# The rounded part of the inner values of a feed-forward layer: written by a second ScalarE pass instead of a VectorE cast

## The chip, the cores and the metric

The kernel runs on one core of a Trainium2 chip. The metric is the device time of one execution in microseconds (us); where several runs were made, their median. The engines are called by their names or as the profile has them: PE is TensorE (PEld its weight loads), DVE is VectorE, ACT is ScalarE, POOL is GpSimd, SP is SyncE.

## The reference

One transformer layer in float32 over 16 sequences of 512 tokens with 256 features: attention with 8 heads, then a feed-forward part with 1024 inner values. The part that the change touches is the last line but one.

```python
x = L0_attn_h_t                                   # (16, 512, 256)
x = x + attention(layernorm(x))                   # 8 heads, softmax(q k / sqrt(160)) v, W_O
h = relu(layernorm(x) @ quantize(W1).T + b1)      # (16, 512, 1024), weights -1, 0, 1
x = x + h @ quantize(W2).T + b2
```

## The kernel before

All work is written out by hand for five engines, each with its own queue of instructions. The engines meet at semaphores (`then_inc`, `wait_ge`). The kernel goes through **steps** s = -2 to 17. A step holds the attention of sequence s, the projections of sequence s + 1, the output and second normalization of s - 1 and the feed-forward part of s - 2. The steps from 2 to 13 are a loop over pairs of steps; the others are unrolled. Step 15 has no projections, step 16 no attention, step 17 only the feed-forward part.

A step is cut into 32 **slots** (h, t): 8 heads by 4 segments of 128 tokens. In each slot TensorE makes a tile of scores in one of two banks `ST` (lines 859 and 860), which ScalarE turns into exponentials `E` (line 491). The scores of a slot wait for the exponential of two slots before. TensorE also makes a tile for the row maxima in one of two banks `MX` (line 872), which VectorE reduces (`rowmax`, line 671), and every fourth slot the product with the values (bank `U`, line 885). GpSimd adds the exponentials (`esum`, line 436).

To these slots two lists of tasks are tied, each list with one bank of its own. List A (bank `GA`): X0, X1 transpose the normalized input, K makes the keys (five ScalarE activations, lines 516 and 521, then VectorE's `cq`, `KA`, `KB`), Q0 to Q7 the queries of a head (ScalarE lines 545 and 546, then a VectorE subtraction, line 747, which frees the bank), S the `const` terms (line 930, read at line 742), R0 and R1 the shifts by the row maximum (four ScalarE copies, line 535). List F (bank `GF`): H0 to H7 make the inner values, 128 of the 1024 at a time, in the slots (0,0), (0,2), (1,0) and so on to (3,2); O0, O1 the attention output; T0, T1 transposes; Y0 to Y3 the second product, for 128 tokens each (lines 971 and 972). For scale: H1 and K lie in the slots (0,2) and (0,3), Q0 and H3 in (1,2), S in (2,0), Q1 in (2,1), H5 in (2,2), R1 in (2,3), Q2 in (3,1).

The second product wants its inner values in two parts, `hh` (rounded to the matmul's format) and `hl` (the rest). An H task therefore goes: TensorE fills the bank (lines 964 and 965, `gf_full`); ScalarE applies bias and relu and writes one of three buffers, named in the trace `ob`, `xT`, `xT` (line 561), which frees the bank (`gf_free`); VectorE casts the buffer to `hh` (line 765, `hh_done`); GpSimd, or VectorE itself in the last two steps, subtracts (lines 441 and 769, `hl_done`). ScalarE writes a buffer only after the subtraction that last read it. H0 and H1 use the same buffer, `ob`. VectorE takes up its part of a task some half slots later than the task's own slot (`LAG`). GpSimd takes its part at the end of the task's slot, behind the sums. In the last two steps the H tasks alternate between `GF` and `GA`.

Of the kernel before, what the change touches and what calls it, by code (L numbers as in the profile page):

```python
# [25 lines left out]
ACT = mybir.ActivationFunctionType  # L26
# [61 lines left out]
def layer_kernel(nc, x, W_DQ, b_DQ, W_UQ, b_UQ, W_DKV, b_DKV, W_UK, b_UK, W_UV, b_UV, W_QR, b_QR, W_KR, b_KR,  # L88
# [8 lines left out]
    NF = F // P  # L97
# [11 lines left out]
    with ctx:  # L109
        def sb(name, shape, dt=F32):  # L110
            return ctx.enter_context(nc.sbuf_tensor(name, shape, dt))

        def sem(name):
            return ctx.enter_context(nc.semaphore(name))
# [19 lines left out]
        b1col = sb("b1col", [P, NF])  # L134
# [28 lines left out]
        hh = sb("hh", [P, NF, S], F32R)  # L163
# [52 lines left out]
        gf_full = sem("gf_full")  # L216
        gf_free = sem("gf_free")
# [25 lines left out]
        yln_done = sem("yln_done")  # L243
        x2b_done = sem("x2b_done")
        yh_done = sem("yh_done")
        hh_done = sem("hh_done")
        hl_done = sem("hl_done")
        o_sent = [sem(f"o_sent{i}") for i in range(2)]

        def wait(eng, s, value):  # L250

            if isinstance(value, int) and value <= 0:
                return
            eng.wait_ge(s, value)
# [8 lines left out]
        def f_index(st, task):  # L263
            mine = [t for t in TASKS_F.values() if st.has_f(t)].index(task)
            return mine if not st.full and st.s == 1 else (st.s - 2) * len(TASKS_F) + 4 + mine
# [13 lines left out]
        def f_bank(st, n):  # L279

            return GF if st.full or st.sm or n % 2 == 0 else GA
# [11 lines left out]
        def hidden_order(st):  # L293

            return (0, 0, 1, 2, 0, 1, 2, 0) if st.full or st.qk else (1, 2, 0, 1, 2, 0, 1, 2)

        def hidden(st, f):
            return (hf, xT[:, 0, :], xT[:, 1, :])[hidden_order(st)[f]]  # L300

        def hidden_before(st, f):

            order = hidden_order(st)
            return max([g + 1 for g in range(f) if order[g] == order[f]], default=0)
# [84 lines left out]
        @block.gpsimd  # L390
        def _(pool):
            g = nc.gpsimd
            g.memset(ident[:, :], 0.0).then_inc(cst, 1)
            g.memset(headmask[:, :], 0.0).then_inc(cst, 1)
            pool.wait_ge(cst, 2)
            g.affine_select(out=ident[:, :], in_=ident[:, :], compare_op=ALU.not_equal, fill=1.0, base=0,
                            pattern=[[-1, P]], channel_multiplier=1).then_inc(cst, 1)
            g.affine_select(out=headmask[:, :], in_=headmask[:, :], compare_op=ALU.not_equal, fill=1.0, base=-W,
                            pattern=[[-1, G]], channel_multiplier=1).then_inc(cst, 1)

            g.memset(ones32[:, :], 1.0).then_inc(o_sent[0], 16)
            g.memset(neghalf[:, :], -0.5).then_inc(o_sent[1], 16)
            g.memset(ones128, 1.0).then_inc(cst, 1)
            g.memset(negmagic, -MAGIC).then_inc(cst, 1)
            g.memset(shift[:, :, :].bitcast(F32), 0.0).then_inc(cst, 1)
            pool.wait_ge(cst, 7)

            def step(st):
                s = st.s
                for h in range(SLOTS):  # L410
                    for t in range(SEGS):
                        if st.out and (h, t) == AT["add b_attn"]:

                            pool.wait_ge(xr_in, s * 16)
                            g.tensor_tensor(x2[1 - st.par][:, :, :], x2[1 - st.par][:, :, :],
                                            battn[:, None, :].broadcast_to([P, NT, D]), ALU.add).then_inc(xb_done, 1)
                        if st.ln and (h, t) == AT["ln pow"]:
                            pool.wait_ge(ve_done, s + 3)
                            g.tensor_tensor(rstd[:, 0, :], vareps[:, 0, :], neghalf[:, :], ALU.pow).then_inc(rs_done, 1)
                        if st.out and (h, t) == AT["ln2 pow"]:  # L420
                            pool.wait_ge(ve2_done, s)
                            g.tensor_tensor(rstd[:, 1, :], vareps[:, 1, :], neghalf[:, :], ALU.pow).then_inc(rs2_done, 1)
                        if st.out and (h, t) == AT["add b2"]:
                            pool.wait_ge(yln_done, s)
                            g.tensor_tensor(x2[1 - st.par][:, :, :], x2[1 - st.par][:, :, :],
                                            b2row[:, None, :].broadcast_to([P, NT, D]), ALU.add).then_inc(x2b_done, 1)
                        if st.sm and t >= 1:

                            pool.wait_ge(e_done, s * H * NT + h * NT + t + 1)
                            if t == 1 and h % G == 0:  # L430

                                wait(pool, l_full, s * NG + h // G)
                            if t > 1:
                                pool.wait_ge(es_done, s * 3 * H + 3 * h + t - 1)
                            first = E[:, h, 0, :] if t == 1 else esum[:, h % G, :]
                            g.tensor_tensor(esum[:, h % G, :], first, E[:, h, t, :], ALU.add).then_inc(es_done, 1)  # L436
                        task = TASKS_F.get((h, t), "")
                        if st.ffn and st.sm and task.startswith("H"):
                            f = int(task[1])
                            pool.wait_ge(hh_done, (s - 2) * NF + f + 1)  # L440
                            g.tensor_tensor(hl[:, f, :], hidden(st, f), hh[:, f, :], ALU.subtract).then_inc(hl_done, 1)  # L441
            steps(pool, step)

        @block.scalar
        def _(act):
            a = nc.scalar
# [101 lines left out]
            def act_f_task(st, task, n):  # L548
                kind, fbank = task[0], f_bank(st, n)
                if kind == "T":  # L550
                    act.wait_ge(gf_full, n + 1)
                    a.activation(yh[:, int(task[1]), :], fbank[:, :], ACT.Copy).then_inc(yh_done, 1)
                elif kind == "H":
                    f = int(task[1])
                    act.wait_ge(gf_full, n + 1)
                    if hidden_before(st, f):
                        act.wait_ge(hl_done, (st.s - 2) * NF + hidden_before(st, f))
                    if f == hidden_order(st).index(0):
                        for i in range(2):
                            act.wait_ge(o_sent[i], 8 * NT * (st.s - 2) + 16)  # L560
                    a.activation(hidden(st, f), fbank[:, :], ACT.Relu, bias=b1col[:, f:f + 1]).then_inc(gf_free, 1)

            steps(act, step, q_weights)

# [1 line left out]
        def _(dve):  # L566
            v = nc.vector
# [182 lines left out]
            def dve_f_task(st, task, n):  # L750
                kind, fbank = task[0], f_bank(st, n)
                if kind == "O":
                    i = int(task[1])
                    dve.wait_ge(gf_full, n + 1)
                    dve.wait_ge(xb_done, st.s)
                    two = x2[1 - st.par][:, 2 * i:2 * i + 2, :].rearrange("p t d -> p (t d)")
                    v.tensor_tensor(two, fbank[:, :], two, ALU.add).then_inc(gf_free, 1)
                elif kind == "T":
                    k = int(task[1])
                    dve.wait_ge(yh_done, (st.s - 1) * KD + k + 1)  # L760
                    v.tensor_tensor(yl[:, k, :], fbank[:, :], yh[:, k, :], ALU.subtract).then_inc(gf_free, 1)
                elif kind == "H":
                    f = int(task[1])
                    dve.wait_ge(gf_free, n + 1)
                    v.tensor_copy(hh[:, f, :], hidden(st, f)).then_inc(hh_done, 1)  # L765
                    if not st.sm:

                        dve.wait_ge(hh_done, (st.s - 2) * NF + f + 1)
                        v.tensor_tensor(hl[:, f, :], hidden(st, f), hh[:, f, :], ALU.subtract).then_inc(hl_done, 1)  # L769
                elif kind == "Y":  # L770
                    i = int(task[1])
                    dve.wait_ge(gf_full, n + 1)
                    if i == 0:
                        dve.wait_ge(x2b_done, st.s - 1)
                    if i == 0:
                        dve.wait_ge(hl_done, (st.s - 1) * NF)
                    if i >= 2:
                        dve.wait_ge(o_sent[i % 2], 8 * NT * (st.s - 2) + 32)
                    v.tensor_tensor(ob[:, i % 2, :], fbank[:, 0:D], x2[st.par][:, i, :], ALU.add).then_inc(gf_free, 1)  # L779
# [222 lines left out]
```

## Time and profile before

| | |
|---|---|
| three runs, median | 1138.34 us (1137.16 to 1146.83) |
| the profiled execution, its span | 1140.2 us |
| TensorE busy | 1034.1 us, 91% |
| VectorE busy | 914.5 us, 80% |
| GpSimd busy | 746.7 us, 65% |
| ScalarE busy | 672.2 us, 59% |

The span is that of one profiled execution, from its first to its last instruction. Busy time of TensorE is modelled at the ends of its matmuls, so a busy TensorE need not be at its peak. In the single rows of the trace the first number is the start and the second the duration, both in us; "128x512 f32" is partitions by elements; the brackets at the end hold how long the engine had been idle and what ended that.

### The profile page before, as it was taken

The numbers are of one execution on the slowest core, as the hardware profiler recorded it, in microseconds if no ns is written. First come the engines' busy times: TensorE is split into PE (matmuls) and PEld (weight loads), VectorE is DVE, ScalarE is ACT, GpSimd is POOL, SyncE is SP. The second block draws the span as 40 slices with busy tenths as digits, with TensorE's granted clock in tenths as the row PEclk, the third lists the DMA queues.
The fourth block names the chain that finished last, engine by engine and source line by source line (L and its number), as shares of the span: only waits on it lengthen the run. The fifth ranks groups of instructions, "written<-read, shape, count | busy, mean of one in ns | idle before, by whom it ended". The sixth has DMA issues, their size and how long they took to land.

```text
span 1140.2 us, 18852 instructions
## 1 busy us (share of the span) xinstructions
PE 1034.1 (91%) x5424; PEld 672.4 (59%) x5424; DVE 914.5 (80%) x1690; ACT 672.2 (59%) x1203; POOL 746.7 (65%) x573
## 2 busy tenths in 40 slices
PE   4778889999999999999999998999999999999877
PEld 3454445656656565665656565665656566665556
DVE  4869787888898887889888888988888887886563
ACT  4376647575575746566574656657565755755311
POOL 0046667768686776867677676768667786769710
PEclk9788899999999999999999999999999999999998
DMA  6010001010100101010100101010010100010100
GB/s 178 1 38 1 19 1 38 10 47 6 51 0 14 41 14 42 5 51 0 37 19 14 41 9 47 0 37 18 14 42 10 46 5 33 1 37 1 38 15 23
DMA packets 31051, 29.82 MB, mean 26 GB/s; under 512 B 3728, under 2 KB 30640, under 8 KB 30992
## 3 DMA queue, kind: packets, MB, share of 16 engines
q1 hardware_dynamic: 30992, 29.19, 8.1%
q8 instruction: 17, 0.28, 0.1%
q14 instruction: 42, 0.34, 0.1%
HBM read 20.79 MB, written 8.39 MB: 26 GB/s over the span
## 4 chain that ended last, share of the span: by engine, by line
PE 55%; DVE 24%; issue 12%; ACT 6%; DVEq 1%; DMA 0%; SPq 0%; POOL 0%; ACTq 0%
PE bST L859 7%; DVE rowmax L671 7%; PE bU L885 7%; PE bMX L872 7%; PE bST L860 6%; PE bGF L954 5%; PE bGF L972 4%; PE bGF L971 4%; DVE QA L747 3%; PE bGA L920 3%; PE bL L894 2%; PE bGF L964 2%; DVE un L696 2%; PE bGF L965 2%; PE bGA L926 2%
## 5 line engine op out<-in xcount | busy, mean ns | idle before, releaser
L491 ACT ACTIVATE E<-bST 128x512 f32<-128x512 f32 x512 | 300.6, 596 | 287.9 <-PE bST L860 284.5
L671 DVE TENSOR_REDUCE rowmax<-bMX 128x1 f32<-128x512 f32 x512 | 340.2, 674 | 88.1 <-PE bMX L872 70.2
L436 POOL TENSOR_TENSOR esum<-esum,E 128x512 f32<-128x512 f32 x256 | 336.0, 1312 | 44.2 <-ACT E L491 30.6
L872 PE MATMUL bMX<-KA,QA 128*128 128x512 f32 x512 | 229.9, 449 | 26.1 <-DVE rowmax L671 25.3
L859 PE MATMUL bST<-QA,KA 128*128 128x512 f32 x512 | 227.8, 445 | 17.5 <-ACT E L491 17.5
L436 POOL TENSOR_TENSOR esum<-E 128x512 f32<-128x512 f32 x128 | 164.4, 1285 | 100.4 <-ACT E L491 82.8
L860 PE MATMUL bST<-QB,KB 68*128 68x512 f32 x512 | 205.2, 401 | 0.0
L859 PEld LDWEIGHTS bST<-QA,KA 128*128 128x128 f32 x512 | 98.2, 192 | 149.7 <-ACT E L491 103.4
L872 PEld LDWEIGHTS bMX<-KA,QA 128*128 128x128 f32 x512 | 99.9, 195 | 75.8 <-DVE rowmax L671 49.9
L885 PE MATMUL bU<-E,V 128*32 128x512 f32 x1024 | 137.3, 608 | 0.8 <-DVE un L701 0.8
L696 DVE RECIPROCAL un<-bL 128x128 f32<-128x128 f32 x128 | 121.0, 947 | 1.1 <-PE bL L894 0.6
L971 PE MATMUL bGF<-w2T,hh 128*128 128x256 f32 x480 | 118.4, 284 | 2.5 <-DVE hl L769 2.5
L972 PE MATMUL bGF<-w2T,hl 128*128 128x256 f32 x480 | 118.3, 284 | 0.0
L441 POOL TENSOR_TENSOR hl<-xT,hh 128x512 fp32r<-128x512 f32 x58 | 75.1, 1294 | 48.7 <-DVE hh L765 48.7
L860 PEld LDWEIGHTS bST<-QB,KB 68*128 68x128 f32 x512 | 98.5, 192 | 12.2
L964 PE MATMUL bGF<-yh,w1T 128*128 128x512 f32 x240 | 94.8, 395 | 0.6 <-DVE ob L779 0.5
L971 PEld LDWEIGHTS bGF<-w2T,hh 128*128 128x128 f32 x480 | 92.1, 192 | 5.4 <-issue 2.9
L965 PE MATMUL bGF<-yl,w1T 128*128 128x512 f32 x240 | 94.2, 392 | 0.0
L972 PEld LDWEIGHTS bGF<-w2T,hl 128*128 128x128 f32 x480 | 92.2, 192 | 2.6
L747 DVE TENSOR_TENSOR QA<-bGA,QA 64x512 fp32r<-64x512 f32 x128 | 89.0, 695 | 5.4 <-ACT QA L545 1.3
L545 ACT ACTIVATE QA<-bGA 128x512 fp32r<-128x512 f32 x128 | 76.7, 599 | 8.6 <-PE bGA L926 8.5
L535 ACT ACTIVATE QB<-bGA,headmask 4x512 fp32r<-4x512 f32 x128 | 76.7, 667 | 1.9 <-PE bGA L939 1.0
(148 smaller groups left out, 1476.0 us busy)
## 6 DMA issues: line engine op xcount, KB each, us to landing
xln<-in_L_attn_h_t SPq DMA_DIRECT2D x16, 512.0 KB, 3.5
x<-in_L_attn_h_t SPq DMA_DIRECT2D x16, 512.0 KB, 3.8
out<-ob SPq DMA_DIRECT2D x64, 128.0 KB, 1.7
E<-in_L_ffn_W SPq DMA_DIRECT2D x2, 1024.0 KB, 5.7
E<-in_L_attn_W_O SPq DMA_DIRECT2D x1, 1024.0 KB
E<-in_L_attn_W_UQ SPq DMA_DIRECT2D x1, 128.0 KB
E<-in_L_attn_W_UK SPq DMA_DIRECT2D x1, 128.0 KB
b2row<-in_L_ffn_b SPq DMA_DIRECT2D x1, 128.0 KB
```

The costliest lines, as they stand in the source:

```text
L436: g.tensor_tensor(esum[:, h % G, :], first, E[:, h, t, :], ALU.add).then_inc(es_done, 1)
L491: a.activation(E[:, h, t, :], ST[t % 2][:, :], ACT.Exp, scale=SCALE).then_inc(e_done, 1)
L671: v.reduce_max(rowmax[:, head, t:t + 1], MX[t % 2][:, :], AX.X).then_inc(mx_done, 1)
L696: v.reciprocal(un[:, gr, c], L[:, c]).then_inc(rec_done, 1)
L747: v.tensor_tensor(QA[W:2 * W, h, :], GA[W:2 * W, :], QA[W:2 * W, h, :], ALU.subtract).then_inc(ga_free, 1)
L859: mm(ST[t % 2][:, :], KA[st.par][:, tok], QA[:, h, :], start=True, stop=False)
L860: mm(ST[t % 2][:, :], KB[st.par][0:W + G, tok], QB[:, h, :], start=False, stop=True).then_inc(st_full, 1)
L872: mm(MX[t % 2][:, :], QA[:, head, tok], KA[p][:, :], start=True, stop=True).then_inc(mx_full, 1)
L885: last = mm(U[r, :], V[p][:, i, :], E[:, gr * G + j, i, :], start=(i == 0), stop=(i == NT - 1))
L964: mm(fbank[:, :], w1T[:, k, f], yh[:, k, :], start=(k == 0), stop=False)
L971: mm(fbank[:, 0:D], hh[:, f, q], w2T[:, f, :], start=(f == 0), stop=False)
L972: last = mm(fbank[:, 0:D], hl[:, f, q], w2T[:, f, :], start=False, stop=(f == NF - 1))
```

## The change

ScalarE writes the buffer as before, but signals `hid_done`; then it reads the bank once more with the same bias and relu, writes `hh` directly, and only then frees the bank. VectorE's cast goes. GpSimd waits for both signals before it subtracts, and so does VectorE in the last two steps. The wait on `gf_full` between the two passes names a count that belongs to the task before H0.

```diff
-        hh_done = sem("hh_done")
+        hid_done = sem("hid_done")
...
-                            pool.wait_ge(hh_done, (s - 2) * NF + f + 1)
+                            pool.wait_ge(hid_done, (s - 2) * NF + f + 1)
+                            pool.wait_ge(gf_free, f_index(st, task) + 1)
                             g.tensor_tensor(hl[:, f, :], hidden(st, f), hh[:, f, :], ALU.subtract).then_inc(hl_done, 1)
...
-                    a.activation(hidden(st, f), fbank[:, :], ACT.Relu, bias=b1col[:, f:f + 1]).then_inc(gf_free, 1)
+                    a.activation(hidden(st, f), fbank[:, :], ACT.Relu, bias=b1col[:, f:f + 1]).then_inc(hid_done, 1)
+
+                    wait(act, gf_full, f_index(st, "H0"))
+                    a.activation(hh[:, f, :], fbank[:, :], ACT.Relu, bias=b1col[:, f:f + 1]).then_inc(gf_free, 1)
...
-                    dve.wait_ge(gf_free, n + 1)
-                    v.tensor_copy(hh[:, f, :], hidden(st, f)).then_inc(hh_done, 1)
                     if not st.sm:
-
-                        dve.wait_ge(hh_done, (st.s - 2) * NF + f + 1)
+                        dve.wait_ge(hid_done, (st.s - 2) * NF + f + 1)
+                        dve.wait_ge(gf_free, n + 1)
                         v.tensor_tensor(hl[:, f, :], hidden(st, f), hh[:, f, :], ALU.subtract).then_inc(hl_done, 1)
```

## Rows read from the trace of the kernel before

**Rows 1.** The page's busy time: us, share of the span, instructions.
```profile
PE 1034.1 (91%) x5424; PEld 672.4 (59%) x5424; DVE 914.5 (80%) x1690; ACT 672.2 (59%) x1203; POOL 746.7 (65%) x573
```

**Rows 2.** Busy time of each engine in one step of the middle stretch, with columns.
```profile
core 0: us, PE busy (x) PEld busy (x) DVE busy (x) ACT busy (x) POOL busy (x), PEclk, DMA share, GB/s
...
566.20:632.40 66.20, 62.20 (x334) 40.31 (x333) 56.23 (x104) 41.11 (x75) 47.81 (x36) 1.00 0.07 24
```

**Rows 3.** Groups by line and shape: the casts; busy us, mean ns, idle before.
```profile
L765 DVE CAST hh<-ob 128x512 fp32r<-128x512 f32 x58 | 41.3, 712 | 21.2 <-ACT ob L561 20.4
...
L765 DVE CAST hh<-xT 128x512 fp32r<-128x512 f32 x70 | 37.6, 537 | 7.6 <-ACT xT L561 7.6
```

**Rows 4.** Timeline of ScalarE, steps A and B: H1, E, K, H2, QA, H5, R1, then K.
```profile
575.32 0.69 ACT L561 ACTIVATE ob<-bGF,b1col 128x512 f32<-128x512 f32 x1 [2.56 <-POOL hl L441]
575.90 0.59 ACT L491 ACTIVATE E<-bST 128x512 f32<-128x512 f32 x1
576.52 2.07 ACT L516 ACTIVATE un<-bGA,bc 32x512 f32<-32x512 f32 x3
...
580.64 0.69 ACT L561 ACTIVATE xT<-bGF,b1col 128x512 f32<-128x512 f32 x1
...
582.18 0.61 ACT L545 ACTIVATE QA<-bGA 128x512 fp32r<-128x512 f32 x1
...
590.79 0.69 ACT L561 ACTIVATE xT<-bGF,b1col 128x512 f32<-128x512 f32 x1 [0.62 <-PE bGF L965]
...
591.99 2.40 ACT L535 ACTIVATE QB<-bGA,headmask 4x512 fp32r<-4x512 f32 x4
...
641.72 2.07 ACT L516 ACTIVATE un<-bGA,bc 32x512 f32<-32x512 f32 x3 [0.58 <-PE bGA L920]
```

**Rows 5.** Timeline of GpSimd, step A: the subtractions for H0 and H2, a sum.
```profile
574.02 1.26 POOL L441 TENSOR_TENSOR hl<-ob,hh 128x512 fp32r<-128x512 f32 x1 [0.36 <-DVE hh L765]
...
582.73 1.28 POOL L441 TENSOR_TENSOR hl<-xT,hh 128x512 fp32r<-128x512 f32 x1 [2.14 <-DVE hh L765]
...
585.32 1.29 POOL L436 TENSOR_TENSOR esum<-esum,E 128x512 f32<-128x512 f32 x1
```

**Rows 6.** Timeline of TensorE's weight loads, step A: loads that had to wait.
```profile
580.66 0.19 PEld L859 LDWEIGHTS bST<-QA,KA 128*128 128x128 f32 x1 [2.19 <-ACT E L491]
...
587.14 0.19 PEld L926 LDWEIGHTS bGA<-cq,AQ 98*128 98x128 f32 x1 [0.55 <-DVE const L742]
...
592.53 0.19 PEld L872 LDWEIGHTS bMX<-KA,QA 128*128 128x128 f32 x1 [0.84 <-DVE rowmax L671]
594.44 0.19 PEld L926 LDWEIGHTS bGA<-cq,AQ 98*128 98x128 f32 x1 [0.45 <-ACT QB L535]
```

**Rows 7.** Timeline of TensorE's matmuls: H3 and S of step A, O0 of step 16.
```profile
581.76 0.40 PE L964 MATMUL bGF<-yh,w1T 128*128 128x512 f32 x1
...
584.71 0.60 PE L930 MATMUL bGA<-AC,cq 98*128 98x8 f32 x4 [0.42 <-DVE QA L747]
...
1093.24 3.47 PE L954 MATMUL bGF<-M,un 128*128 128x256 f32 x8 [2.54 <-DVE un L701]
```

**Rows 8.** Timeline of VectorE, step A: from the cast of H2 to `mfull`.
```profile
582.24 0.41 DVE L765 CAST hh<-xT 128x512 fp32r<-128x512 f32 x1
582.57 1.28 DVE L671 TENSOR_REDUCE rowmax<-bMX 128x1 f32<-128x512 f32 x2
583.88 0.69 DVE L747 TENSOR_TENSOR QA<-bGA,QA 64x512 fp32r<-64x512 f32 x1
...
585.43 1.23 DVE L634 TENSOR_TENSOR mfull<-rowmax,const 128x16 f32<-128x16 f32 x1
```

**Rows 9.** Timeline of ScalarE in step 17: H3 and H7.
```profile
1119.72 0.69 ACT L561 ACTIVATE xT<-bGA,b1col 128x512 f32<-128x512 f32 x1 [0.36 <-PE bGA L965]
...
1123.68 0.69 ACT L561 ACTIVATE xT<-bGA,b1col 128x512 f32<-128x512 f32 x1 [0.35 <-PE bGA L965]
```

**Rows 10.** Timeline of VectorE in step 17: the last subtraction.
```profile
1125.32 0.69 DVE L769 TENSOR_TENSOR hl<-xT,hh 128x512 fp32r<-128x512 f32 x1
```

## The prediction

> **What bounds the kernel.** I read the busy shares first, then one step of the middle stretch, then the lists of single instructions of that step. The busy shares [rows 1] give TensorE 91% and VectorE 80%. The row of one step [rows 2] shows TensorE busy for 62.20 of 66.20 us, VectorE for 56.23, ScalarE for 41.11 and GpSimd for 47.81. So at most 4 us a step can be won, and only where TensorE waits. The edit takes work from the second most loaded engine and gives it to one that is idle 25 us a step, which looks like a plain gain. But the eight H tasks all lie in the first half of the step, and what counts is who holds TensorE there. The question is therefore asked wait by wait.
>
> **What is removed.** The 128 casts of line 765: 41.3 us with `ob` as input and 37.6 us with `xT` [rows 3], 78.9 us in all, 0.62 us each. A cast in the trace takes 0.41 us when nothing disturbs it; the rest is waiting beside GpSimd. **What is added.** 128 ScalarE passes from the bank. H1 starts at 575.32 and the next activation at 575.90 [rows 4]: a pass holds the queue for 0.58 us and its result comes 0.69 us after its start. That is 128 x 0.58 = 74 us for ScalarE, 4.6 us a step. The extra wait on `gf_full` is for a count passed long before: nothing. **What moves.** `gf_free` of an H task, and so the bank, comes 0.58 us later. GpSimd's subtraction no longer waits for a VectorE queue that reaches its cast late; it waits for the second pass.
>
> The order within a step, with offsets against the old times (step A, the first of a loop pair, around 575 us; step B around 640):
>
> *K.* H1 is written to `ob`, which GpSimd must first have read for H0. In A that read waited for the cast, 0.36 us, at 574.02 [rows 5], so H1 begins 0.36 earlier and its two passes end at 0.58 - 0.36 = +0.22 against before. The exponential, the five K activations and the next exponential follow in the queue, and TensorE's score matmul at 580.66 waits for that last one (2.19 us of idle weight loading) [rows 6]. So A pays 0.22. In B, H1 waits for `ob` too, but K then waits 0.58 us for TensorE at 641.72 [rows 4], which hides the second pass: 0. If neither cover held, each step would pay 0.58.
>
> *H3.* H2 starts at 580.64 [rows 4]. With two passes its bank is free at 580.64 + 0.22 + 0.58 + 0.69 = 582.13 in A; TensorE wants it for H3 at 581.76 + 0.22 = 581.98 [rows 7]. With the signal, 0.2 us; the same in B. The offset is now +0.4 in A, +0.2 in B.
>
> *S.* This task waits 0.42 us for VectorE's QA subtraction at 584.71 [rows 7]. A cast of 0.41 us stands before the reductions and that subtraction at 582.24 [rows 8]; without it they start 0.33 us earlier (the next instruction started at 582.57). Against the K offset this puts S at 0.22 - 0.33 = -0.1 in A, and the H3 loss is swallowed. ScalarE's QA copy, at 582.18 before [rows 4], is late by 0.22 + 0.58 = 0.8 us and ends at 583.6; VectorE comes to the subtraction at 583.88 - 0.1 = 583.8, so ScalarE does not take over, if only by 0.2 us. In B the two come out level, and I take -0.2 there. Bounds: no gain at S (ScalarE is late), or the full 0.42.
>
> *Q1.* Its 0.55 us at 587.14 [rows 6] goes back to `const` on VectorE behind `mfull`, a 128x16 operation that took 1.23 us and ended at 586.66 [rows 8], right when GpSimd's 1.29 us sum, begun at 585.32, was over [rows 5]. GpSimd's subtraction for H2 started at 582.73 after waiting 2.14 us for the cast; now it can start at 582.13, and both sums and `mfull` come 0.6 earlier. I take 0.3 of the 0.55, since part of that gap is there at any switch of bank. Offset -0.4 in A, -0.5 in B. Bounds: 0 and 0.55. The Trainium skill, SBUF — State Buffer (SBUF: two separate sides), says that VectorE and GpSimd take one port pair as an exclusive lock, each for a whole instruction. The trace agrees (1.23 us, ending with the sum). By that rule a GpSimd instruction that follows without a pause could also keep `mfull` out once more and lose 1.3 us; I leave this to the slower rival.
>
> *Q2.* Here the edit costs. H5 starts on ScalarE at 590.79, then comes an exponential, then R1's four copies from 591.99 to 594.39 [rows 4], and TensorE starts Q2 at 594.44, when they are done [rows 6]. H5 waited for TensorE, so nothing ahead of it is slack. The second pass of H5 lies inside this chain: +0.58 in both. TensorE's wait for `rowmax` at 592.53, 0.84 us, the longest on VectorE, lies inside the same interval: when the casts go it vanishes, but TensorE then only stands longer before Q2. It is worth nothing. Offset at Q2: +0.2 in A, +0.1 in B, mean +0.15. Behind Q2 a bank that comes later (H7 before O0) and reductions that come earlier are each about 0.1; I set them against each other.
>
> The steps with H, Q and K together are 13 (s = 2 to 14): 13 x 0.15 = **+2.0 us**. Step 15 has no Q or K behind it: 0.
>
> *The two last steps.* Here VectorE also subtracts. In s = 16, TensorE waits 2.54 us for `un` at 1093.24 [rows 7]; the casts of H2 to H6, five of 0.41 us, go from the VectorE queue ahead of it, which runs without a pause there, and one ScalarE pass (of H6) is put in: 0.58 - 2.05 = **-1.5 us** (bounds -2.5 and +0.6). In s = 17 two banks alternate; H3 at 1119.72 and H7 at 1123.68 [rows 9] make 0.99 us a task. H1 must wait for both passes of H0: +0.58. Then each bank is held 0.58 longer, over two banks 0.29 a task, six times: +1.74. The last subtraction waits for one more pass, +0.58, and had been 0.95 behind its activation (1124.37 to 1125.32 [rows 9, 10]), which goes. In all **+2.0 us**.
>
> Sum: +2.0 - 1.5 + 2.0 = **+2.5 us**. The profiled execution spans 1140.2 us, which becomes 1142.7. The median of the runs, 1138.34 us, lies 1.9 below that span; there the forecast is **1140.8 us**.
>
> **The rivals.** About 1% (11 us) is what a measurement of this kernel can tell from no change.
>
> Slower: *ScalarE takes over at S, and GpSimd's sums keep `mfull` late.* The VectorE gains at S and Q1 fail, and a step pays 0.1 at K, 0.2 at H3 and 0.58 at Q2 = 0.9: 13 x 0.9 + 0.5 for the last steps = +12 us, 1150.5; with K uncovered in every step it pays 1.36, and the time is 1156.5. It decides once the QA copy slips by 0.5 us more than worked out. For it speaks that ScalarE goes without a pause from H1 to that copy in A [rows 4]; against it that it stood idle for 0.62 us before H5. The Trainium skill, ScalarE: Activation LUTs (Rules for kernel authors), advises VectorE and not ScalarE for relu; by it the work should stay where it was. The trace agrees with it in length (0.69 us a pass against 0.41 a cast).
>
> Faster: *VectorE was what held TensorE, and the Q2 chain gives way.* If the pass of H5 were hidden, a step would win 0.43 (0.15 - 0.58), and with the 0.84 at 592.53 about 1.3: -6 to -17 us, with +0.5 for the last steps, so 1122 to 1133; over half of that span is beyond the 1%. For it speak the VectorE waits of TensorE in every step; against it that Q2 starts at the end of R1's copies in A as in B.
>
> *The edit does nothing measurable because GpSimd's start merely moves* coincides with the forecast and has no time of its own.
>
> **Chances.** Forecast, within 1%: 0.68. Slower rival: 0.18. Faster rival: 0.14. The range takes in both rivals' near ends and most of the bounds (S and Q1 without gain +6.5 us, with their whole waits -5, all of H3 or K's cover lost +3 to +6): 1129 to 1153, which leaves about 2 in 10 outside. From the same cases: faster by over 1% 0.14, within 1% 0.68, slower 0.18.
>
> **What would show it.** In the profile after: no line-765 group, and a second relu group of 128 at about 0.69 us; GpSimd's wait for the cast gone; the wait of S for QA and of Q1 for `const` shorter; the `rowmax` wait near the sixth H gone but the wait of Q2 for ScalarE's copies longer by about 1 us; Y0 of the last step later by 2 us after H7. Wrong would be: a wait of the score matmuls for exponentials that was not there before, or Q2 waiting no longer than now.

## The result

The changed kernel takes 1155.18 us, the median of four runs that lie within 0.3 us of each other. The kernel before, run beside it, had a median of 1141.47 us. The ratio is 1.0109, with a 95% interval of 1.0078 to 1.014. So the change makes the kernel about 1.1% slower, and the time lies outside the range of 1129 to 1153 us. The runs of the kernel before spread over 10 us (1137 to 1147 us), those of the changed kernel hardly; more on that at the end. The profiled execution spans 1153.2 us against 1140.2.

The page of the changed kernel, first line and some groups (they answer to [rows 1] and [rows 3]):

```profile
PE 1035.1 (90%) x5424; PEld 669.8 (58%) x5424; DVE 848.1 (74%) x1562; ACT 742.6 (64%) x1331; POOL 738.6 (64%) x573
...
L928 PE MATMUL bGA<-cq,AQ 98*128 98x512 f32 x128 | 55.8, 436 | 33.6 <-ACT QB L536 18.1
```

VectorE lost 66 us of work, where the sums had 79; ScalarE gained 70, where they had 74. TensorE does the same work in a longer span: it now stands 33.6 us in front of its Q tasks, where it stood 11.4 us before. The groups by line and shape say what else has grown: `mfull` and, above all, `shift`, two operations on 128x16 elements that the change does not touch.

```profile
L565 ACT ACTIVATE hh<-bGF,b1col 128x512 fp32r<-128x512 f32 x120 | 81.9, 683 | 0.0
...
L638 DVE TENSOR_TENSOR mfull<-rowmax,const 128x16 f32<-128x16 f32 x32 | 19.8, 619 | 1.1
L734 DVE CAST cq<-un 96x512 fp32r<-96x512 f32 x16 | 18.8, 1174 | 17.2 <-ACT un L517 17.2
L641 DVE TENSOR_TENSOR shift<-const,mfull 128x16 fp32r<-128x16 f32 x32 | 18.0, 564 | 3.3
```

Two of these groups as they were before the change:

```profile
L926 PE MATMUL bGA<-cq,AQ 98*128 98x512 f32 x128 | 55.9, 437 | 11.4 <-ACT kf L521 3.6 <-DVE QA L747 3.0 <-ACT QB L535 2.3
...
L637 DVE TENSOR_TENSOR shift<-const,mfull 128x16 fp32r<-128x16 f32 x32 | 10.7, 333 | 3.3
```

`shift` took 333 ns in the mean before and takes 564 now, on the same amount of data. The timeline of VectorE in step A shows one step of this (it answers to [rows 8]):

```profile
591.49 0.69 DVE L751 TENSOR_TENSOR QA<-bGA,QA 64x512 fp32r<-64x512 f32 x1 [0.25 <-ACT QA L546]
592.22 0.69 DVE L675 TENSOR_REDUCE rowmax<-bMX 128x1 f32<-128x512 f32 x1
593.04 0.99 DVE L638 TENSOR_TENSOR mfull<-rowmax,const 128x16 f32<-128x16 f32 x1
594.17 1.11 DVE L641 TENSOR_TENSOR shift<-const,mfull 128x16 fp32r<-128x16 f32 x1
595.19 0.18 DVE L746 COPY const<-bGA 128x32 f32<-128x32 f32 x1
```

and that of GpSimd beside it (it answers to [rows 5]):

```profile
591.32 1.30 POOL L436 TENSOR_TENSOR esum<-E 128x512 f32<-128x512 f32 x1
592.70 1.29 POOL L436 TENSOR_TENSOR esum<-esum,E 128x512 f32<-128x512 f32 x1
593.95 1.29 POOL L442 TENSOR_TENSOR hl<-xT,hh 128x512 fp32r<-128x512 f32 x1
595.18 1.30 POOL L436 TENSOR_TENSOR esum<-esum,E 128x512 f32<-128x512 f32 x1
```

`mfull` ends at 594.03, when the sum begun at 592.70 is over (593.99). `shift` would start at 594.17, but GpSimd began the subtraction for H3 at 593.95, without a pause; `shift` ends at 595.28, when that is over (595.24). Before the change GpSimd stood idle there for 1.53 us, waiting for the late cast of H3, and `shift` took 0.19 us:

```profile
586.78 0.19 DVE L637 TENSOR_TENSOR shift<-const,mfull 128x16 fp32r<-128x16 f32 x1
...
588.14 1.27 POOL L441 TENSOR_TENSOR hl<-xT,hh 128x512 fp32r<-128x512 f32 x1 [1.53 <-DVE hh L765]
```

VectorE's copy of `const` stands behind it, and TensorE's Q1 behind that. The weight loads of TensorE that waited (they answer to [rows 6]) in step A:

```profile
588.76 0.19 PEld L861 LDWEIGHTS bST<-QA,KA 128*128 128x128 f32 x1 [2.38 <-ACT E L492]
590.05 0.19 PEld L966 LDWEIGHTS bGF<-yh,w1T 128*128 128x128 f32 x1 [0.52 <-ACT hh L565]
592.31 0.52 PEld L932 LDWEIGHTS bGA<-AC,cq 98*128 98x128 f32 x4 [0.34 <-ACT QB L547]
...
595.42 0.19 PEld L928 LDWEIGHTS bGA<-cq,AQ 98*128 98x128 f32 x1 [1.10 <-DVE const L746]
...
603.34 0.19 PEld L928 LDWEIGHTS bGA<-cq,AQ 98*128 98x128 f32 x1 [1.69 <-ACT QB L536]
```

The wait for `const` has doubled (0.55 to 1.10), that for R1's copies before Q2 has nearly quadrupled (0.45 to 1.69), and the wait of 0.84 for `rowmax` before H6 is gone.

To see this over all steps I took from the timeline of TensorE the start of the first matmul of K, S, Q1, R1, Q2 and O0 in the twelve loop steps (2 to 13), and the mean distance between them. The stretch K to S holds the score matmul that waits for the K activations. Each row is one profiled execution. Each kernel of the experiments stands in the same table, in us a step; "twelve steps" is from K of step 2 to K of step 14.

| kernel | K to S | S to Q1 | Q1 to R1 | R1 to Q2 | Q2 to O0 | O0 to next K | twelve steps |
|---|---|---|---|---|---|---|---|
| before | 10.25 | 2.37 | 3.85 | 3.47 | 5.08 | 40.37 | 784.6 |
| changed | 10.22 | 3.02 | 3.84 | 4.11 | 4.98 | 40.44 | 799.1 |
| changed, GpSimd pauses | 10.12 | 2.42 | 3.81 | 4.10 | 4.98 | 40.51 | 791.2 |
| changed, H5 old | 10.18 | 3.03 | 3.83 | 3.47 | 4.98 | 40.48 | 791.6 |
| changed, shift late | 10.16 | 2.28 | 4.23 | 3.61 | 4.98 | 40.49 | 788.9 |
| changed, H3 and H5 old | 10.34 | 2.30 | 3.84 | 3.46 | 4.98 | 40.52 | 785.2 |
| changed, H5 old, shift late | 10.33 | 2.25 | 4.18 | 3.14 | 4.96 | 40.48 | 784.1 |
| before, H3 new | 10.27 | 3.00 | 3.85 | 3.46 | 5.67 | 40.37 | 799.4 |
| before, H3 new, GpSimd pauses | 10.32 | 2.34 | 3.83 | 3.47 | 5.69 | 40.31 | 791.5 |
| before, H5 new | 10.25 | 2.30 | 3.84 | 4.05 | 5.68 | 40.37 | 798.0 |
| before, H5 and H6 new | 10.24 | 2.32 | 3.85 | 4.04 | 4.93 | 40.30 | 788.1 |
| before, shift late | 10.23 | 2.16 | 3.76 | 3.46 | 4.93 | 40.35 | 778.6 |

The twelve steps have grown by 14.5 us, 1.2 us each: +0.65 between S and Q1 and +0.64 between R1 and Q2, and nothing else of size. Differences of up to 0.2 in the column K to S say little: in seven of these executions TensorE's granted clock fell to the lower level for 3.4 us in one or two of the loop's steps, and K to S is 0.4 to 1.5 us longer there. In the changed kernel this was step 12.

How `shift` is lost shows best step by step. In the kernel before, one of the two small operations met GpSimd in every step, but never both: `mfull` took 1.2 to 1.3 us and `shift` 0.19 in nine steps, and `mfull` 0.19 and `shift` 1.08 in the other three, where S to Q1 was shortest (2.17). In the changed kernel both are held up in eleven of twelve steps, and S to Q1 is 3.1 us; in step 12 only `shift` is, and S to Q1 is 2.21. So the loss between S and Q1 comes from the two being held up one after the other.

The table leaves two causes to be tested: that GpSimd's earlier start shuts `shift` out ("port"), and that the pass of H5 lies in the chain before Q2 ("chain"). The rival is the plain reading of the busy shares, that ScalarE has too much to do and every pass costs its part ("ScalarE load").

### The profile page after: what moved, and what is told of

The parts are those of the page before. It is cut to its first block, busy times and chain, and to the rows that moved or that the text cites. A ratio compares the mean times of both kernels' runs of the same rounds, so it can differ in the third digit from the quotient of the medians.

```text
span 1153.2 us, 18896 instructions
## 1 busy us (share of the span) xinstructions
PE 1035.1 (90%) x5424; PEld 669.8 (58%) x5424; DVE 848.1 (74%) x1562; ACT 742.6 (64%) x1331; POOL 738.6 (64%) x573
## 4 chain that ended last, share of the span: by engine, by line
PE 56%; DVE 15%; issue 14%; ACT 12%; POOL 2%; DVEq 0%; ACTq 0%; DMA 0%; POOLq 0%
PE bU L887 8%; PE bST L861 7%; PE bMX L874 6%; PE bST L862 6%; PE bGF L956 5%; DVE rowmax L675 4%; PE bGF L974 4%; PE bGF L973 4%; ACT E L492 4%; PE bGA L928 3%; PE bL L896 2%; PE bGF L966 2%; PE bGF L967 2%; ACT QB L536 2%; DVE xln L711 2%
## 5 line engine op out<-in xcount | busy, mean ns | idle before, releaser
L436 POOL TENSOR_TENSOR esum<-esum,E 128x512 f32<-128x512 f32 x256 | 328.7, 1284 | 45.2 <-ACT E L492 32.0
L874 PEld LDWEIGHTS bMX<-KA,QA 128*128 128x128 f32 x512 | 100.6, 196 | 60.2 <-DVE rowmax L675 33.6
L966 PE MATMUL bGF<-yh,w1T 128*128 128x512 f32 x240 | 98.8, 412 | 2.5 <-ACT hh L565 0.7
L928 PE MATMUL bGA<-cq,AQ 98*128 98x512 f32 x128 | 55.8, 436 | 33.6 <-ACT QB L536 18.1
```

Source lines behind the costliest of these rows:

```text
L874: mm(MX[t % 2][:, :], QA[:, head, tok], KA[p][:, :], start=True, stop=True).then_inc(mx_full, 1)
L966: mm(fbank[:, :], w1T[:, k, f], yh[:, k, :], start=(k == 0), stop=False)
```

## The experiments

In the mixed kernels below, a task done "old" has one ScalarE pass that frees the bank, and VectorE casts; a task done "new" has the two passes. `old_way(st)` is the set of old tasks of a step, and the counts of the semaphores are kept apart:

```diff
+                    if f in old_way(st):
+                        a.activation(hidden(st, f), fbank[:, :], ACT.Relu, bias=...).then_inc(gf_free, 1)
+                    else:
                         a.activation(hidden(st, f), fbank[:, :], ACT.Relu, bias=...).then_inc(hid_done, 1)
                         wait(act, gf_full, f_index(st, "H0"))
                         a.activation(hh[:, f, :], fbank[:, :], ACT.Relu, bias=...).then_inc(gf_free, 1)
...
+                    if f in old_way(st):
+                        dve.wait_ge(gf_free, n + 1)
+                        v.tensor_copy(hh[:, f, :], hidden(st, f)).then_inc(hc_done, 1)
```

**A wait more on GpSimd.** The changed kernel, with the pause put back.

```diff
                             f = int(task[1])
+                            if f == 3:
+                                pool.wait_ge(sh_done, s * NG + 2)
                             pool.wait_ge(hid_done, (s - 2) * NF + f + 1)
```

> The changed kernel, with one wait added: GpSimd's subtraction for H3 waits until VectorE has written the second shift (sh_done), so that GpSimd pauses there as it did before the change. Theory 'port': the missing gain at Q1 comes from the 128x16 shift operation, which is shut out by GpSimd's subtraction for H3 (1.11 us instead of 0.19). With the pause the shift takes 0.19 again, TensorE's wait before Q1 falls from 0.68 to about 0 and a step is 0.8 us shorter: about 11 us less than the changed kernel, 1144 us. Rival 'ScalarE': the 128 passes load ScalarE and that alone makes all else late; a wait more on GpSimd cannot help: 1155 us or more. Rival 'subtraction late': holding GpSimd back delays what waits for it: over 1157 us.

Measured: 1148.47 us, ratio to the kernel before 1.0066 (1.0037 to 1.0095). The twelve steps take 791.2 us, 7.9 less than in the changed kernel, and 7.2 of it lie between S and Q1 (3.02 to 2.42). A kernel that waits more is faster. On VectorE:

```profile
589.42 0.97 DVE L640 TENSOR_TENSOR mfull<-rowmax,const 128x16 f32<-128x16 f32 x1
590.52 0.19 DVE L643 TENSOR_TENSOR shift<-const,mfull 128x16 fp32r<-128x16 f32 x1
591.01 0.19 DVE L748 COPY const<-bGA 128x32 f32<-128x32 f32 x1 [0.30 <-issue]
```

and on GpSimd, with the pause:

```profile
589.06 1.28 POOL L436 TENSOR_TENSOR esum<-esum,E 128x512 f32<-128x512 f32 x1
590.95 1.28 POOL L444 TENSOR_TENSOR hl<-xT,hh 128x512 fp32r<-128x512 f32 x1 [0.60 <-DVE shift L643]
```

`shift` is back at 0.19 us. The gain is 0.6 a step and not the 0.8 expected, because `mfull` is still shut out by the sum (0.97 us) and `const` comes 0.3 us late behind it. "ScalarE load" expected no gain.

**H5 alone done the old way.** `OLD = (5,)` in the steps with attention.

> The changed kernel, with only H5 done the old way (one ScalarE pass that frees the bank, VectorE cast). Theory 'chain': the second pass of H5 stands between TensorE's H5 and Q2 (H5, exponential, four copies of R1, Q2) and costs its 0.58 us in each of 13 steps: 7.5 us less than the changed kernel, about 1147.5 us; TensorE's wait before Q2 falls from 1.27 to about 0.7 or less. Rival 'ScalarE load': every pass costs the same share of the 14 us, so one of eight gives back 1.8 us: 1153.5 us. Rival 'VectorE': the cast back on VectorE delays reductions and eats the gain: 1155 us.

Measured: 1151.2 us, ratio 1.0088 (1.0054 to 1.0123). The median fell by 4 us only, but the twelve steps by 7.5 (799.1 to 791.6), and R1 to Q2 is at 3.47, exactly that of the kernel before; no other stretch moved by more than 0.04. The wait for R1's copies fell from 24.6 to 18.1 us over the run. One pass of eight holds half of the loss: "chain", and not an even share. That the whole profiled execution gained less than its loop has to do with its end: from Y0 of step 17 to the last instruction it took 14.06 us, the changed kernel 11.35, with the lower clock level in the first and not in the second.

**H3 alone done the new way.** The kernel before with one task moved, `OLD = (0, 1, 2, 4, 5, 6, 7)`.

> The kernel before, with only H3 of the steps with attention done the new way (second ScalarE pass, no cast), all else old. Theory 'port': GpSimd's subtraction for H3 then follows its sum without a pause and shuts out the shift operation by 1.1 us in most steps; Q1 is late by up to 1.1 us, 13 steps: 10 to 14 us more than the kernel before, although one of eight tasks has moved. Rival 'ScalarE load': one eighth of the whole loss, about +1.8 us. Rival 'VectorE relief': a cast less, 0 to -2 us.

Measured: 1154.4 us, ratio 1.0117 (1.0084 to 1.015). One pass of eight costs as much as all eight. S to Q1 grows by 0.63, as "port" had it. But another 0.59 stands between Q2 and O0, which no theory had. The timeline of VectorE and GpSimd in that stretch holds the reason; it is shown with the next kernel, where it is the same.

**H5 alone done the new way.**

> The kernel before, with only H5 of the steps with attention done the new way. Theory 'chain': TensorE's wait before Q2 grows by 0.58 us in 13 steps: about 7.5 us more than the kernel before. Rival 'ScalarE load': +1.8 us. Rival 'VectorE relief': the wait for rowmax of 0.84 us just ahead goes and makes up for it: 0 us or less.

Measured: 1158.93 us, ratio 1.0132 (1.0084 to 1.0179). R1 to Q2 grows by 0.58, to the hundredth what a pass takes. Q2 to O0 grows by 0.60 again. The timeline of VectorE there, in the middle step:

```profile
605.03 1.37 DVE L791 CAST hh<-xT 128x512 fp32r<-128x512 f32 x1 [1.02 <-ACT xT L581]
606.32 0.68 DVE L726 TENSOR_TENSOR un<-bU,un 128x512 f32<-128x512 f32 x1
606.92 0.67 DVE L696 TENSOR_REDUCE rowmax<-bMX 128x1 f32<-128x512 f32 x1
```

and that of GpSimd beside it:

```profile
603.59 1.28 POOL L460 TENSOR_TENSOR hl<-xT,hh 128x512 fp32r<-128x512 f32 x1
604.83 1.29 POOL L451 TENSOR_TENSOR esum<-esum,E 128x512 f32<-128x512 f32 x1
```

The cast of H6 takes 1.37 us instead of 0.73: it came 0.2 us after GpSimd had begun a sum and waited for its end. TensorE then stood 0.47 us for `rowmax` just before O0. In the kernel before, the cast met the end of a subtraction instead, which was over 0.4 us after it came:

```profile
595.77 0.73 DVE L765 CAST hh<-xT 128x512 fp32r<-128x512 f32 x1
...
594.93 1.28 POOL L441 TENSOR_TENSOR hl<-xT,hh 128x512 fp32r<-128x512 f32 x1
```

In both kernels the cast starts 1.3 us after Q2. GpSimd's next sum started 1.74 us after Q2 before and starts 1.1 us after it now, so the sum now begins before the cast and holds it up. The same holds with H3 alone new: there the cast takes 1.3 us in all twelve steps too.

**The second shift behind the copy of `const`.** The changed kernel; nothing else moves.

```diff
-      "shift 0": (6, 0), "shift 1": (1, 3),
+      "shift 0": (6, 0), "shift 1": (2, 0),
```

> The changed kernel, with the second shift (mfull and shift on VectorE) moved from slot (1,3) to (2,0), so that VectorE copies const, which frees the bank for Q1, ahead of it instead of behind it. Theory 'port': mfull and shift are still shut out by GpSimd, but nobody waits for them there: the stretch from S to Q1 falls from 3.02 us to about 2.2 us, 0.8 us in each of 13 steps, about 10 us less than the changed kernel, 1145 us. Rival 'ScalarE load': the order on VectorE does not matter, 1155 us. Rival 'moved wait': the shut-out operations now delay the reductions behind them and TensorE's next MX matmul by the same amount: 1153 to 1157 us.

Measured: 1145.65 us, ratio 1.0024 (1.0003 to 1.0044); twelve steps 788.9 us, 10.2 less. S to Q1 falls to 2.28. `mfull` is still held up (1.10 us in the step shown; 1.24 to 1.27 in the others, where `shift` takes 1.11 besides), but Q1 no longer stands behind it. Q1 to R1 grows by 0.39 and R1 to Q2 falls by 0.50, which nearly cancel.

```profile
589.52 0.19 DVE L746 COPY const<-bGA 128x32 f32<-128x32 f32 x1 [0.73 <-PE bGA L932]
589.86 0.69 DVE L675 TENSOR_REDUCE rowmax<-bMX 128x1 f32<-128x512 f32 x1
590.58 1.10 DVE L638 TENSOR_TENSOR mfull<-rowmax,const 128x16 f32<-128x16 f32 x1
```

**H3 and H5 old, the other six new** (and all old in the last step).

> The changed kernel, with H3 and H5 done the old way in the steps with attention, and all eight in the last step (17); the other six tasks, and all of step 16, keep the second ScalarE pass. If the two mechanisms (GpSimd's subtraction for H3 behind its sum; H5's pass in front of R1's copies) are all that costs, both losses go: 8 + 8 us less in the loop, 2 less in the last step: about 1137 us, 5 us under the kernel before. Rival 'ScalarE load': two of eight tasks back, 1155 - 3.6 - 2 = 1149.5 us. Rival 'the casts collide': as in the kernel with only H5 new, a cast is shut out by GpSimd and delays the reductions: 1143 us.

Measured: 1139.55 us, ratio 0.9969 (0.9945 to 0.9994). The loop is at 785.2 us, within 1 us of the kernel before, with six of eight passes on ScalarE. The two named mechanisms are the whole loss of the loop.

**H5 old and the shift late** (and all old in the last step).

> The changed kernel with both repairs: H5 done the old way in the steps with attention (and all eight tasks in step 17), and the second shift moved behind the const copy. Theory 'port' and 'chain' together: S to Q1 2.2 us, R1 to Q2 as in the kernel before: 1155 - 10 - 8 - 2 = 1135 us, under the kernel before. Rival 'ScalarE load': 1155 - 1.8 - 2 = 1151 us.

Measured: 1138.03 us, ratio 0.9967 (0.9946 to 0.9988); twelve steps 784.1. Under the kernel before, as expected, but 3 us less so. To know what of it is owed to the change, the next one.

**The late shift in the kernel before.**

> The kernel before, with the second shift moved behind the const copy and nothing else. It is the measure for the kernel with both repairs: what it gains is owed to the order on VectorE and not to the change. Theory 'port': the 0.55 us that TensorE's load for Q1 waited go in part: S to Q1 falls from 2.37 to about 2.1 us, 3 to 4 us less than the kernel before. Rival: the reductions behind are late instead, 0 us.

Measured: 1136.03 us, ratio 0.9943 (0.9917 to 0.997); twelve steps 778.6, 6.0 less, more than expected: besides S to Q1 (0.21) also Q2 to O0 (0.15) and Q1 to R1 (0.09) are shorter; the cast of H6 between Q2 and O0 now takes 0.43 us instead of 0.7. So the order on VectorE is worth more without the change than with what is left of it (784.1). The moved passes buy nothing in the loop. The largest difference between these two kernels stands between Q1 and R1 (4.18 against 3.76); what makes it is not shown.

**H3 new with the pause.** The kernel that cost 14.8 us in the loop, with the same wait on GpSimd as in the first experiment.

> The kernel before with only H3 done the new way (as in the run that cost 14 us in the loop), and GpSimd's subtraction for H3 waits until the second shift is written. ScalarE carries the same extra pass as in that run; only the moment at which GpSimd starts differs. Theory 'port': S to Q1 goes back from 3.00 to about 2.3 us, and since the step is then in the old rhythm the cast of H6 is no longer shut out either, so Q2 to O0 goes back from 5.67 to 5.08 us: the twelve loop steps take about 785 us, as in the kernel before, 1141 us in all. Rival 'ScalarE load': the pass is still there, so its cost is too: 799 us for the twelve steps. Rival 'two causes': only the shift is freed and the cast of H6 stays shut out: 792 us.

Measured: 1148.93 us, ratio 1.0062 (1.0032 to 1.0093); twelve steps 791.5 us. S to Q1 is back at 2.34, so that part is the `shift`. Q2 to O0 stays at 5.69. My expectation of 785 us was wrong and the rival "two causes" right: the cast of H6 still takes 1.1 to 1.4 us. The reason given in the expectation, that the old rhythm would be back, did not hold: in the middle step GpSimd starts the sum in question 1.12 us after Q2 with the pause and 1.08 without it, against 1.74 in the kernel before.

**H5 and H6 new.** One pass more and one cast fewer than with H5 alone.

> The kernel before with H5 and H6 done the new way in the steps with attention: one more ScalarE pass and one cast fewer than in the run with H5 alone, whose twelve loop steps took 798.0 us. Theory 'port': the 0.6 us between Q2 and O0 in that run is the cast of H6, shut out by GpSimd for 0.9 us on VectorE ahead of the reductions; without this cast the stretch falls from 5.68 to about 5.0 us, and the twelve steps take 790 to 792 us, 6 to 8 less although ScalarE does more. Rival 'ScalarE load': one more pass costs as the first did, 800 us or more.

Measured: 1146.07 us, ratio 1.0035 (1.0013 to 1.0056); twelve steps 788.1 us, 9.9 less than with H5 alone. Q2 to O0 is at 4.93. More work on ScalarE made it faster, because the cast that was shut out is gone. The load of ScalarE is not the cause.

**The best version.** The late shift, and the new way only in step 16.

> What the runs point to: the kernel before with the second shift behind the const copy, and with the new way only in step 16, where VectorE also subtracts and ScalarE has no exponentials. Compared with the run that has the late shift alone (1136.0 us): in step 16 the un product, and with it O0, comes 1.6 us earlier, as in the changed kernel: about 1134.5 us. Rival: nothing is left of it, because the half level of the TensorE clock falls on another stretch: 1136 us.

Measured: 1131.59 us, ratio 0.9922 (0.9894 to 0.995), the fastest of all. Its twelve steps (778.5) are those of the kernel with the late shift alone. The interval of that one reaches down to 0.9917, so the part that step 16 adds is not settled by the times. In the profiled executions H0 to O0 of step 16 takes 14.90 us against 16.35 with the late shift alone, and the matmuls of O0 take 1.97 us against 3.49.

## Why the prediction was wrong

The step that failed is the one called *Q1*. "both sums and `mfull` come 0.6 earlier. I take 0.3 of the 0.55": in its place S to Q1 became 0.65 longer. That is 0.95 a step, 12 us over 13 steps. The forecast was +2.5 us and the profiled span grew by 13.0, so this one term is more than the whole miss. The part that was foreseen did come: counted from S in step A, `mfull` ends 0.24 us earlier (1.95 to 1.71 us). But `shift` behind it ends 0.70 us later (2.26 to 2.96), and the prediction gave it no term. I had GpSimd's earlier start right, and even wrote down the rule that decides it: the Trainium skill, SBUF — State Buffer (SBUF: two separate sides), has the shared port pair as an exclusive lock for a whole instruction. I applied it to `mfull` only. The operation after it, `shift`, takes two inputs from SBUF as well, and the subtraction for H3 that waited for the same cast now starts in the gap between the two. By the rule a 128x16 operation can cost as much as the 128x512 one it meets. The trace agrees: 1.07 to 1.12 us in all twelve loop steps, against 0.19 in nine and 1.08 in three of them before. The last sentence of *Q1* did see that GpSimd without a pause could hold an operation up "once more", but left it to the slower rival, whose sum has no term for it.

*K.* Predicted +0.22 in A and 0 in B. TensorE's wait for the exponential at that score matmul grew by 0.05 to 0.19 us in the A steps from 4 on (1.29 to 1.48 in step 8). In B it stayed at 0.69 to 0.71 in four of six steps and rose to 1.00 in two, steps 9 and 11. So the cover in B held, but not always.

*H3.* Right: its weight load waits 0.52 us for the second pass, and its matmul follows the one before it 0.25 us later than it did, where 0.2 was predicted.

*S.* Predicted an offset of -0.1 in A and -0.2 in B. The mean from K to S moved by -0.03, but this takes in step 12 with its low clock (10.80 to 11.82); without it the mean is -0.12. TensorE's wait of about 0.4 us for QA, which stood in eleven of the twelve steps, is gone. ScalarE did take over, though: the subtraction waited 0.25 us for its copy, which the prediction held to be close.

*Q2.* Right: +0.58 predicted, +0.64 measured, and 0.58 and 0.64 in the kernels that move H5 alone. The `rowmax` wait of 0.84 was indeed worth nothing.

*The last steps.* In step 16, from H0 to O0, 16.46 us became 14.87: -1.6 where -1.5 was predicted. The rows of O0 and, in step 17, of Y0 (the first answers to [rows 7]):

```profile
1108.48 1.97 PE L956 MATMUL bGF<-M,un 128*128 128x256 f32 x8 [0.96 <-DVE un L705]
...
1141.90 0.36 PE L973 MATMUL bGF<-w2T,hh 128*128 128x256 f32 x1 [2.25 <-DVE hl L771]
```

In step 17, from H0 to Y0, 11.61 became 13.67: +2.06 where +2.0 was predicted. Yet the end came 3 us earlier than these terms and the loop's 14.5 us allow. From O0 of step 16 to H0 of step 17 took 21.30 us before and 19.75 now, and from Y0 to the end 14.05 and 11.35. In both stretches TensorE's granted clock differs. The windows of the kernel before, with O0 of step 16 and the first outputs of step 17 (the number before the last two is the granted clock):

```profile
1093.00:1096.80 3.80, 3.47 (x8) 2.52 (x8) 1.17 (x4) 0.00 (x0) 0.00 (x0) 0.57 0.00 0
1096.80:1100.00 3.20, 2.50 (x14) 2.30 (x15) 1.11 (x2) 0.00 (x0) 0.00 (x0) 1.00 0.00 0
1126.00:1129.30 3.30, 3.04 (x16) 2.78 (x16) 0.07 (x2) 0.00 (x0) 0.00 (x0) 0.65 0.00 0
1129.30:1134.00 4.70, 4.29 (x20) 4.29 (x21) 0.78 (x2) 0.00 (x0) 0.00 (x0) 0.52 0.08 28
```

and those of the changed kernel:

```profile
1108.00:1110.50 2.50, 1.97 (x8) 1.44 (x8) 1.04 (x3) 0.82 (x2) 0.00 (x0) 1.00 0.00 0
...
1141.90:1144.10 2.20, 2.15 (x16) 1.95 (x16) 0.01 (x1) 0.00 (x0) 0.00 (x0) 1.00 0.00 0
```

Before, the eight matmuls of O0 took 3.47 us, most of it at the lower level (1.2 GHz, 0.5 in the profile), after TensorE had stood 2.54 us; now 1.97 us at the full level (2.4 GHz), after 0.96 us. At Y0 the pauses were 2.51 and 2.25 us and the clocks 0.65 and 1.00. The other kernels' traces say how far this can be relied on. At O0 the shorter wait did it each time: in all seven kernels with the 0.96 us wait O0 ran at the full level (1.97 us). In the six with waits of 1.85 to 2.54 us it took 1.97 us twice and 2.40 to 3.49 us four times. The gain behind Y0 is not shown to belong to the change: with the same step 17 and waits of 2.24 and 2.25 us, the kernel with the pause took 12.83 us from Y0 to the end and the one with H5 old 14.06. So 2.7 us of the profiled span hang on the clock level at the end and not on a wait that the change shortened.

The chances: within 1% had 0.68 and slower 0.18. The slower rival gave 1150.5 to 1156.5 us, and the measured time lies in it, but partly by luck. It wanted the gains at S and Q1 to fail because ScalarE takes over and `mfull` stays late. At Q1 the gain did fail, for another reason; the wait at S went away. Its 0.9 a step were K, H3 and Q2, and the 0.65 between S and Q1 is no term of it. Of the faster rival, 5 of the 11 us between 1122 and 1133 lie beyond the 1%, not over half as the prediction says.

## What to carry to other kernels

Taking work from a loaded engine also changes when a third engine starts, and an operation on VectorE can then lose most of a GpSimd instruction, whatever its own size: `shift` took 1.11 us instead of 0.19, the cast of H6 1.3 instead of 0.43. Look for small operations on VectorE that read SBUF and stand before something TensorE waits for, above all for two in a row, and put the copy that frees the bank ahead of them: here one changed slot took 6.0 us out of the loop, where no distribution of the casts alone brought it below that of the kernel before (785.2 us at best against 784.6). Where a pass is added, ask whether it lies between a matmul and the one that waits for the next results of the same queue; one of eight passes did, and it cost its full length (0.58 us a step).

## What was not expected

- A pause of GpSimd is worth something: with a wait added, the changed kernel's loop became 7.9 us faster.
- The mean of `cq`'s cast (line 734) went from 733 to 1174 ns, but that of the subtraction behind it (line 737) fell from 1279 to 681. The two together are no longer than before: here the earlier start of GpSimd only changed which of them is slow.
- The cast of H6 took 0.43, 0.73 or 1.3 us depending on a shift of a few tenths of a us in the step. From 0.73 to 1.3 costs 0.6 us a step, as much as half of the whole loss of the change; the changed kernel itself does not pay it, since it has no such cast.
- The runs of the kernel before spread over 10 us. In the profiled executions the lower level of TensorE's clock covered between 38.7 and 69.3 us, at other places each time; whether this makes the spread was not tried. It can't be all of it: of 31 runs of that kernel the fastest had a mean granted clock of 0.979 and the slowest, 9.0 us longer, 0.976. As an estimate from the two figures, this is 7 us more at the lower level, and what runs there takes at most twice as long (O0 3.47 us against 1.97), so it costs 3.5 us at most.
